# Recurrent weights loaded and split during the last batch's second attention, in the projection weights' tile

### What is the reference?

```python
x = x + L0(x, cond)      # attention over channels, 16 heads
x = x + L1(x, cond)      # FiLM + RMS norm, attention over tokens, 16 heads
x = x + L2(cond, x)      # GRU over 256 steps, state starts from cond
x = x + L3(x)            # attention over block sums, layer norm

# L2, one step
gi = x_t @ W_ih + b_ih               # W_ih, W_hh: 512 x 1536
gh = h @ W_hh + b_hh
r = sigmoid(i_r + h_r); z = sigmoid(i_z + h_z)
n = tanh(i_n + r * h_n)
h = (1 - z) * n + z * h
```

### What was edited?

The load of W_hh is issued in the attention block, after the last spreading of the second attention's queries and keys and once the last value projection is done, into `wqkv`, the tile of the projection weights. ScalarE and VectorE split it into `rep` after the last group of the last batch's second attention is divided by its sums, ahead of that batch's residual. ScalarE waits for the W_ih split, which reads `rep`. In the recurrence the load, the four casts and the four residuals are gone.

```diff
@@ build
+        w_hh = (halves_of_weights(rep), sem("w_ld"), sem("w_hi"), sem("w_lo"))
...
+def halves_of_weights(rep):
+
+    words = rep[:, :, :, :].rearrange("p n h d -> p (n h d)")[:, 0:2 * DC * 3 * D].rearrange("p (s c n) -> p s c n", s=2, c=DC)
+    return [words[:, n, :, :] for n in range(2)]
...
@@ attention, lone_order
             yield "inv1", G - 1
             yield "out1", G - 1
+            yield "w_hh", 0
             for oc in range(DC):
                 yield "res", oc
             yield "xT", 0
@@ attention, sync
                 spread1(b)
+            sp.wait_ge(v1_ps, B)
+            sp.dma_start(wqkv[:, :, :], W_hh.rearrange("(c p) n -> p c n", p=P)).then_inc(w_ld, 16)
@@ attention, scalar
+            def split_w_hh():
+                act.wait_ge(w_ld, 16)
+                act.wait_ge(w_ih_lo, DC)
+                for k in range(DC):
+                    nc.scalar.activation(w_part[0][:, k, :], wqkv[:, k, :], ACT.Copy, scale=WS).then_inc(w_hi, 1)
@@ attention, vector
+            def split_w_hh():
+                for k in range(DC):
+                    dve.wait_ge(w_hi, k + 1)
+                    nc.vector.scalar_tensor_tensor(out=w_part[1][:, k, :], in0=wqkv[:, k, :], scalar=WS, in1=w_part[0][:, k, :],
+                                                   op0=ALU.mult, op1=ALU.subtract).then_inc(w_lo, 1)
@@ recurrence
-        staged = later[:, 0:DC * 3 * D].rearrange("p (c n) -> p c n", c=DC)
...
-            sp.dma_start(staged, W_hh.rearrange("(c p) n -> p c n", p=P)).then_inc(w_ld, 16)
...
             for m in range(MC):
-                if W_HH_FROM <= m < W_HH_FROM + DC:
-                    k = m - W_HH_FROM
-                    if k == 0:
-                        act.wait_ge(w_ld, 16)
-                    nc.scalar.activation(w_part[0][:, k, :], staged[:, k, :], ACT.Copy, scale=WS).then_inc(w_hi, 1)
                 evacuate(0, m, pG[m % 2], m >= RZ)
...
-            for k in range(DC):
-                dve.wait_ge(w_hi, k + 1)
-                nc.vector.scalar_tensor_tensor(out=w_part[1][:, k, :], in0=staged[:, k, :], scalar=WS, in1=w_part[0][:, k, :],
-                                               op0=ALU.mult, op1=ALU.subtract).then_inc(w_lo, 1)
```

More of the change, by code:

```diff
@@ L68, in build @@
         w_ih = (w_in, sem("w_ih_ld"), sem("w_ih_hi"), sem("w_ih_lo"))
+        w_hh = (halves_of_weights(rep), sem("w_ld"), sem("w_hi"), sem("w_lo"))
         attention(nc, sem, sb, x, cond, Wq0, Wk0, Wv0, b0, W_emb, b_emb, g_norm, W_qkv, g_q, g_k, W_out,
-                  mask_rows, parts0, parts1, pA, pB, pC, pD, xT, ident, condT, rep, W_ih, w_ih)
+                  mask_rows, parts0, parts1, pA, pB, pC, pD, xT, ident, condT, rep, W_ih, w_ih, W_hh, w_hh)
         woT = sb(top, "woT", [P, DC, D])
@@ L78, in build @@
         norm_from = (cond, rms_w, beta, gamma)
-        recurrence(nc, sem, sb, W_ih, W_hh, b_ih, b_hh, Wk3, Wo3, pA, pB, pC, pD, xT, ident, condT, rep, w_ih, woT, block_sums,
+        recurrence(nc, sem, sb, b_ih, b_hh, Wk3, Wo3, pA, pB, pC, pD, xT, ident, condT, rep, w_ih, w_hh, woT, block_sums,
                    norm, norm_from)
@@ L95, in attention @@
 def attention(nc, sem, sb, x, cond, Wq0, Wk0, Wv0, b0, W_emb, b_emb, g_norm, W_qkv, g_q, g_k, W_out,
-              mask_rows, parts0, parts1, pA, pB, pC, pD, xT, ident, condT, rep, W_ih, w_ih):
+              mask_rows, parts0, parts1, pA, pB, pC, pD, xT, ident, condT, rep, W_ih, w_ih, W_hh, w_hh):
     w_in, w_ih_ld, w_ih_hi, w_ih_lo = w_ih
+    w_part, w_ld, w_hi, w_lo = w_hh
     with ExitStack() as ctx:
@@ L918, in steps @@
                         split_w_ih()
+                    elif kind == "w_hh":
+                        split_w_hh()
                     elif kind == "row":
@@ L1129, in _, with recurrence @@
                     nc.gpsimd.tensor_tensor(x1[b % 2][:, c, :], x1[b % 2][:, c, :], y[:, c, :], ALU.add).then_inc(x1_ok, 1)
-def recurrence(nc, sem, sb, W_ih, W_hh, b_ih, b_hh, Wk3, Wo3, pA, pB, pC, pD, xT, ident, condT, rep, w_ih, woT, block_sums,
+def recurrence(nc, sem, sb, b_ih, b_hh, Wk3, Wo3, pA, pB, pC, pD, xT, ident, condT, rep, w_ih, w_hh, woT, block_sums,
                norm, norm_from):
@@ L1139, in recurrence @@
         w_in, wi_lo = [w_ih[0][:, n, :, :] for n in range(2)], w_ih[3]
-        w_part = rep[:, :, :, :].rearrange("p n h d -> p (n h d)")[:, 0:2 * DC * 3 * D].rearrange("p (s c n) -> p s c n", s=2, c=DC)
-        w_part = [w_part[:, n, :, :] for n in range(2)]
+        w_part, w_lo = w_hh[0], w_hh[3]
         wkT = key_weights(rep)
@@ L1165, in recurrence @@
         later = gi_rz[:, TB:N, :, :].rearrange("p t m b -> p (t m b)")
-        staged = later[:, 0:DC * 3 * D].rearrange("p (c n) -> p c n", c=DC)
         wk, wo = (later[:, DC * (3 + n) * D:DC * (4 + n) * D].rearrange("p (c n) -> p c n", c=DC) for n in range(2))
-        w_ld, b_ld, w_hi, w_lo, b_ok, h_ok, wko_ld, wT_ps, wT_ok, summed = (
-            sem(n) for n in ("w_ld", "b_ld", "w_hi", "w_lo", "b_ok", "h_ok", "wko_ld", "wT_ps", "wT_ok", "summed"))
+        b_ld, b_ok, h_ok, wko_ld, wT_ps, wT_ok, summed = (
+            sem(n) for n in ("b_ld", "b_ok", "h_ok", "wko_ld", "wT_ps", "wT_ok", "summed"))
         x_hi, x_lo, gi_ps, gi_out, begun, seeded, zeros = (
@@ L1189, in recurrence @@
         RZ = 2 * DC
-        W_HH_FROM = 3
         def halves(ps):
```

### What did one profiled run look like?

How to read it: one execution, slowest core, us unless ns; L and a number is a source line. 1 busy time by engine, 2 the same in 40 slices (tenths; PEclk the granted TensorE clock), 3 DMA queues, 4 the chain that set the end, 5 groups by cost and what they waited for, 6 DMA issues and landing times. The chain is left out here.

```text
span 1988.1 us, 87065 instructions
## 1 busy us (share of the span) xinstructions
PE 1862.1 (94%) x33006; PEld 1396.4 (70%) x33006; DVE 1256.6 (63%) x5543; ACT 1090.6 (55%) x4105; POOL 378.6 (19%) x1398
## 2 busy tenths in 40 slices
PE   7877999999999999999978999999999999999996
PEld 4234464464645546464647999999999999999995
DVE  6545474645737366474243777777777777777767
ACT  0342736547364563737553565656565666666555
POOL 3000000000000000000000434343434343333335
PEclk7788999999999999999988999999999999999997
DMA  5222214232041321303223000000000000000002
GB/s 185 77 81 54 84 30 105 62 75 81 22 115 41 86 81 41 97 14 78 72 64 112 1 1 0 0 0 0 0 0 0 0 0 0 0 0 1 0 0 85
DMA packets 103525, 86.73 MB, mean 44 GB/s; under 512 B 15616, under 2 KB 90496, under 8 KB 103440
## 3 DMA queue, kind: packets, MB, share of 16 engines
q1 hardware_dynamic: 102416, 85.43, 15.2%
q10 hardware_dynamic: 640, 0.13, 0.1%
q0 software_dynamic: 384, 0.01, 0.0%
HBM read 60.20 MB, written 21.00 MB: 41 GB/s over the span
## 5 line engine op out<-in xcount | busy, mean ns | idle before, releaser
L1247 PE MATMUL bank_pair_A<-moving,rep 128*128 128x16 f16 x8192 | 318.5, 170 | 2.5 <-ACT bank_pair_C L1338 1.4
L1247 PE MATMUL bank_pair_B<-moving,rep 128*128 128x16 f16 x8192 | 316.1, 170 | 0.0
L1247 PE MATMUL bank_pair_C<-moving,rep 128*128 128x16 f16 x8192 | 316.1, 170 | 0.0
L1247 PEld LDWEIGHTS bank_pair_A<-moving,rep 128*128 128x128 f16 x8192 | 274.4, 96 | 14.2 <-issue 4.1
L1347 ACT ACTIVATE r_gate<-r_pre 128x16 f32<-128x16 f32 x512 | 110.5, 216 | 285.8 <-DVE r_pre L1438 285.8
L1247 PEld LDWEIGHTS bank_pair_C<-moving,rep 128*128 128x128 f16 x8192 | 258.9, 96 | 0.0
L1247 PEld LDWEIGHTS bank_pair_B<-moving,rep 128*128 128x128 f16 x8192 | 258.9, 96 | 0.0
L1234 PE MATMUL bank_pair_D<-x_part,w_in 128*128 128x256 f16 x1536 | 197.7, 274 | 8.2 <-ACT gi_rz L1374 5.6
L1035 DVE TENSOR_REDUCE head_max<-bank_pair_A 128x2 f32<-128x1024 f32 x128 | 156.0, 1219 | 49.4 <-PE bank_pair_A L580 49.2
L1129 POOL TENSOR_TENSOR x<-x,w_in 128x512 f32<-128x512 f32 x8 | 10.2, 1277 | 915.9 <-DMA w_in<-w_in 915.9
L1438 DVE TENSOR_REDUCE r_pre<-bank_pair_A 128x16 f32<-128x32 f32 x512 | 98.1, 192 | 135.5 <-PE bank_pair_A L1247 135.5
(11 more groups left out here) (262 smaller groups left out, 3736.0 us busy)
## 6 DMA issues: line engine op xcount, KB each, us to landing
rep<-parts SPq DMA_DIRECT2D x256, 64.0 KB
parts<-parts SPq DMA_DIRECT2D x48, 256.0 KB, 2.1
q_rep<-parts SPq DMA_DIRECT2D x32, 256.0 KB, 4.9
k_rep<-parts SPq DMA_DIRECT2D x64, 128.0 KB, 2.9
w_in<-in_x_dram SPq DMA_DIRECT2D x8, 512.0 KB, 3.8
x<-in_x_dram SPq DMA_DIRECT2D x8, 512.0 KB, 4.2
w_in<-w_in SPq DMA_DIRECT2D x128, 32.0 KB, 2.0
parts<-parts SPq DMA_DIRECT2D x32, 128.0 KB, 3.2
```

Of the source, the lines that this page charges most:

```text
L1247: last = nc.tensor.matmul(ps[part][:, o:o + 2 * B], w[:, k, (first + c) * P:(first + c) * P + P], moving[j % 2][:, k, :, :].rearrange("p s ...
```

### How fast was the old version?

| what | before |
|---|---|
| median of 3 runs | 1995.98 us (1994.32 to 1999.86) |
| profiled execution, its own time | 1990.01 us |
| its span | 1988.1 us |
| TensorE matmul busy | 1862.1 us (94%) |
| VectorE busy | 1256.6 us (63%) |
| ScalarE busy | 1090.6 us (55%) |
| GpSimd busy | 378.6 us (19%) |
| mean granted TensorE clock | 0.969 |

### Did it help?

New time over old: 0.9952, so close to no change.

The changed kernel took 1987.97 us (median of 6 runs, 1985.17 to 1988.95), the kernel before 1996.71 us (6 runs, 1994.32 to 1999.86). The ratio is 0.9952, with a 95% interval of 0.9939 to 0.9965: 7.0 to 12.2 us less. Forecast were 1988.7 us and a gain of 7.3 us.

What follows compares the result with a forecast made beforehand. TensorE was taken to set the pace between the last attention and the first recurrent step. Wait (5.5 us) plus slow products (1.85 us) gave 7.3 us: 1995.98 - 7.3 = 1988.7 us, range 1985.5 to 1992.5 us.

Steps and rivals of the forecast that it cites:

- The wait (5.5 us): Between last attention and first recurrent step, TensorE's group 5 waits 5.48 us for an evacuation by ScalarE; this goes.
- The slow products (1.85 us): After that gap, at clock 0.65, the next 48 input products take 7.26 us instead of 5.41; 1.85 us saved.
- Wk3 and Wo3 should land before the transposes want them: Ahead of the first recurrent step, both loads move up in the queue and land in time; no separate size given.
- What is added falls into idle time ... half a microsecond to spare: Before the last batch's residual, four ScalarE casts of 1.48 us and four VectorE residuals, about 7.3 us, stay hidden.
- The strongest way to the other side: In the last attention, replicated keys sharing DMA engines with the load land some 9 us later, delaying maxima: 1997.7 us.

### Why was the prediction right, and where its terms were off?

The main cause of the gain is that the load of the recurrent weights W_hh (3072 KB, 12.4 us from issue to landing) no longer stands at the start of the recurrence, where ScalarE waited for it and TensorE then waited 5.48 us for ScalarE. The changed kernel took 1987.97 us against 1996.71 before. With the casts and residuals put back on data already in the chip it took 1987.07 us against 1994.41 for the kernel before in the same runs, still 7.2 us less (ratio 0.9964, interval 3.6 to 10.8 us); with the load alone put back 1991.69 us against 1994.41, only 2.4 us less (ratio 0.9988, interval -0.6 to 5.4 us). These two intervals overlap, so it is the traces that tell the two apart. The stretch that counts goes from the last residual of the attention (VectorE's addition that ends the last batch) to the first seed of the recurrence (ScalarE's copy of input products into a bank ahead of the first step):

| kernel | us |
|---|---|
| before | 35.80 |
| changed | 29.64 |
| changed, with the casts and residuals put back on resident data | 28.69 |
| changed, with the load put back, unused | 34.06 |
| before, with the casts ahead of evacuations 6 to 9 instead of 3 to 6 | 32.09 |
| before, with TensorE kept busy through the wait | 33.95 |

**"The wait (5.5 us)".** The forecast took TensorE's wait for ScalarE, and through it for the load, off the path. Confirmed. The wait is gone from the changed kernel, where 128 products run in one row, and it doesn't come back when the casts and residuals do.

**"The slow products (1.85 us)", 7.3 us in all on the path.** The forecast took the 48 products to be slow (7.26 us instead of 5.41) because of the clock behind the wait, and to be fast without it. The runs agree with the cause: with 48 extra products that kept TensorE busy through the wait, the granted clock stayed at 1.00 instead of 0.65 and the products took 5.67 us. So 1.6 us of the 1.85 are the clock's; the rest didn't go in that run, in which the casts still stood among the evacuations. That run's stretch was 1.85 us shorter, but 0.3 us of this came from a load that landed sooner. The Trainium skill, TensorE: Matmul & The Clock Gate, section "What's actually happening", says that the throttled state is the default and that activity releases it; the run with TensorE kept busy agrees (1.00 throughout), and so does the 0.50 that followed some pauses.

The sum missed by about a microsecond in the profiled execution: the stretch shrank by 6.16 us, not 7.3. That is the term that was mis-sized, since it took the clock for steady everywhere else. The changed kernel's execution had its own spell at 0.50, from 1061.0 to 1064.3 us, 1.1 us after TensorE resumed from a pause of 2.59 us. All six profiled executions have this pause, three of them with the changed attention, and only in this one did the clock fall behind it. So the 0.95 us that it lost against the run with the work put back, whose stretch shrank by 7.11 us, is taken for chance and not for a price of the change. That run shows a smaller loss too: TensorE waited 0.55 us for the first evacuation instead of 0.15, because the bias vectors landed 3.5 us after their issue instead of 3.1 (3.5 to 3.7 us in the three executions with the changed attention, 3.0 to 3.1 us in the three with the old one; why stays open). In the first recurrent steps chance went the other way: from 1088 to 1092 us the clock stood at 0.69 before and at 1.00 after, and the second step began 3.28 us behind the first instead of 4.22.

**"Wk3 and Wo3 should land before the transposes want them".** These are the two loads behind W_hh in the queue. Right, and worth more than the half sentence it got. They now land 6.9 and 8.3 us after issue instead of 13.9 and 16.0. With the load put back unused ahead of them, the transposes waited 3.31 us for Wo3, 1.7 us of slow products followed, and the stretch was back at 34.06 us of the old 35.80. Moving only the casts would have left that wait, as the run with later casts shows (3.52 us). The gain depends on taking the load out of the queue, not on taking the casts off ScalarE.

**"What is added falls into idle time ... half a microsecond to spare".** The forecast put the added casts and residuals into the waits of the last batch. Right in kind, and the margin was wider than forecast. The casts took 5.59 us together and the residuals 6.76 us, not 7.3, and VectorE had 1.34 us to spare. The forecast had scaled up a row of three residuals in 5.50 us, but those had been paced by ScalarE, which did an evacuation between two casts and finished one every 1.87 us; with no evacuations between the casts VectorE ran its four without a gap.

**The strongest way to the other side, pieces of the keys that land late behind the load (9 us lost).** Not seen. The load went out at 1021.50 us, behind the last piece, and the pieces took 2.9 us to land against 2.8 before. The Trainium skill, DMA: Bandwidth & Descriptors, section "Two DMAs through the same engine are not ordered", says that within one queue of one DMA engine descriptors start in order, though a later one may complete before an earlier one has finished writing; the short landing of the pieces agrees with that start order, and so does the late landing of Wo3 behind W_hh.

**The time.** 1988.7 us was forecast and 1987.97 measured, a gain of 7.0 to 12.2 us where 7.3 had been summed. That the time came within 0.7 us is in part luck, as the median of the kernel before moves by more: 1996.71 us in the six runs beside the changed kernel, 1994.41 in the 28 beside the experiments. Against the second the changed kernel is 6.4 us faster, though the two were not timed together. The traces account for 6.2 to 7.1 us in the stretch, and for 7.8 us from the residual of batch 6 to the end (1005.10 us before, 997.26 after), of which 0.9 us is the clock of the first steps and 0.6 us lies ahead of the last residual. For what the timed runs show beyond 7 us the traces give no cause in the change, and they can't say whether it is real or the runs only drew better starts: the start of the kernel alone moves by 6.5 us and more between executions.

### What carries over to other kernels?

A load at the head of a stage can cost twice, as here: once by its own consumer and once by the loads behind it in the queue; before moving work off an engine, ask which of the two the engine waits for, since here 13 us of casts and residuals were free and the 3 MB in front of them were not. A wait on TensorE's path is to be priced with the slow spell that may follow it, here 0.9 to 1.9 us in three executions, while in others none followed a pause as long. And two profiled spans must not be subtracted before the stretches that the change doesn't touch have been compared: here the spans differ by 1.3 us, where the stretch that was changed is 6.2 us shorter.

### What did the runs show of the hardware that was not expected?

The granted clock falls to 0.50 (1.2 GHz, where 1.00 is 2.4 GHz) behind some pauses of TensorE and not behind others of the same length. Behind the pause of 2.59 us between the blocks it fell in one execution (the changed kernel's) and held in the five others; behind a wait of 3.31 us for Wo3 it fell, behind one of 3.52 us for the same load it held. In the first recurrent steps, which follow a wait of TensorE of 1.35 us in five executions and of 0.72 us in one, it fell to 0.50 in three of the six (two of the five, and the one). So a single trace can't say that a change caused such a spell, or took it away, unless the run removes the pause itself.

The first 290 us of this kernel, whose granted clock is 0.71 to 0.88 over the first 200 us, took one of two lengths in the six profiled executions, about 287 us in four and 294 us in two. Between the six this start varies by 8.1 us, the rest of the attention by 3.2 us and the stretch from the first seed to the end by 3.2 us. The start thus sets most of the spread between the profiled executions; that it does so between the timed runs is not shown.
